# A recommendation tower on one core: whole-table subtractions, zeroing moved to ScalarE and DMA, and a copy moved forward

### What does this kernel compute?

```python
def reference(r_dense_proj, ids, tbl_0, ..., tbl_25, W_top1, b_top1, W_top2, b_top2, W_top3):
    e = jnp.stack([tbl_0[ids[:, 0]], ..., tbl_25[ids[:, 25]]], axis=1)          # (512, 26, 128)
    v = jnp.concatenate([r_dense_proj[:, None, :], e], axis=1)                 # (512, 27, 128)
    inter = jnp.einsum('bnd,bmd->bnm', v, v)[:, rows, cols]                    # 351 pairs, upper triangle
    h = jnp.concatenate([r_dense_proj, inter, r_dense_proj], axis=1)           # (512, 607)
    h = jnp.maximum(h @ W_top1 + b_top1, 0.0)                                  # (512, 512)
    h = jnp.maximum(h @ W_top2 + b_top2, 0.0)                                  # (512, 256)
    return h @ W_top3                                                          # (512, 1)
```

### What does the change do?

The low part of a table is subtracted in one instruction instead of two halves. VectorE's zeroing of the `xT` padding becomes a ScalarE copy from a zeroed tile; its zeroing of all of `gram` becomes four DMAs of zero rows into the padding alone. The first table comes in three pieces instead of four, two of them on SyncE's queue and one on ScalarE's; its ten one-hots are built in a row, and PE takes all its high parts, then the remaining id spreads, then all its low parts. The addition of the two dense weights comes after the last one-hot. ScalarE copies unit 12 ahead of the last gram copies of tile 2.

```diff
--- before.py
+++ after.py
@@ -83,7 +83,7 @@
         BUILT_TO.append(sum(PC[:p + 1]))
 
     LAST = NG - 1
-    PIECES = [(0, 2), (2, 5), (5, 8), (8, 10)]
+    PIECES = [(0, 2), (2, 5), (5, 10)]
     assert PC[0] == PIECES[-1][1]
     HALF = B // 2
     assert PC[LAST] % 2 == 0 and HOT_SLOTS[LAST] not in SLOT_COPIES
@@ -268,21 +268,21 @@
                 queue.dma_start(raw[0][a:e, 0, first:end], rows[a:e, first:end]).then_inc(first_in[piece], 16)
 
         def hi_done(j, half):
-            return 2 * j + half + 1 + (len(PIECES) - 2) if j > 0 else (2, 4)[half]
+            return len(PIECES) + 2 * (j - 1) + half + 1
 
         block = ctx.enter_context(nc.Block())
 
         @block.sync
         def _(sp):
             sp.dma_start(idx[:, 0, :], ids[:, 0, :]).then_inc(idx_first, 16)
+            load_first(sp, 0)
             load_first(sp, 1)
-            load_first(sp, 3)
             sp.dma_start(idx[:, 1:, :], ids[:, 1:, :]).then_inc(idx_rest, 16)
             load_tables(sp, 1)
             sp.dma_start(dense_s[:, :, :], dense[:, :, :]).then_inc(dense_in, 16)
...
-            sp.wait_ge(lo_ready, 2 * TABLES_TO[2])
+            sp.wait_ge(lo_ready, TABLES_TO[2])
             sp.dma_start(w1d[:, 0, :], w1[0:D, :]).then_inc(w1_in, 16)
             sp.dma_start(w1d[:, 1, :], w1[D + PAIRS:D + PAIRS + D, :]).then_inc(w1_in, 16)
             sp.dma_start(w1p[:, :, :], w1_pairs).then_inc(w1_in, 16)
@@ -291,6 +291,11 @@
                 sp.dma_start(b2s[:, :], b2.rearrange("(c p) -> p c", p=P)).then_inc(bias_in, 16)
                 sp.dma_start(w2s[:, :, :], w2.rearrange("(c p) n -> p c n", p=P)).then_inc(w2_in, 16)
                 sp.dma_start(w3s[:, :], w3.rearrange("(c p) o -> p (c o)", p=P)).then_inc(w2_in, 16)
+            sp.wait_ge(lo_ready, TABLES_TO[3])
+            for g in range(4):
+                rows = slice(QUAD * g + SLOTS, QUAD * g + QUAD)
+                sp.dma_start(gram[rows].rearrange("p r c b -> p r (c b)"), w1_pairs[rows, 0:2, :]
+                             ).then_inc(gram_zeroed, 16)
             sp.wait_ge(y_copied, TILES)
             sp.dma_start(y_out.rearrange("b o -> o b"), y_row[:, :]).then_inc(y_stored, 16)
             sp.wait_ge(y_stored, 16)
@@ -328,19 +333,19 @@
                     nc.tensor.matmul(ps_ids[j % AT_ONCE][0:RP, :], pick[:, j:j + 1].to_broadcast([RP, RP]), ids_r[:, :],
                                      start=True, stop=True).then_inc(ids_spread, 1)
 
-            def look_up_first(part, half):
+            def look_up_first(part):
                 n = PC[0]
-                for c in range(half * n // 2, half * n // 2 + n // 2):
+                for c in range(n):
                     if part is hi:
                         pe.wait_ge(one_hot_ready, c + 1)
                         pe.wait_ge(hi_ready, [i for i, (a, e) in enumerate(PIECES) if a <= c][-1] + 1)
-                    elif c == half * n // 2:
-                        pe.wait_ge(lo_ready, half + 1)
+                    elif c == 0:
+                        pe.wait_ge(lo_ready, 1)
                     last = nc.tensor.matmul(ps_big[:, 0, :], part_of(part, 0, 0, c), one_hot[:, c // 2, c % 2, :],
                                             start=(part is hi and c == 0), stop=(part is lo and c == n - 1))
                     if part is lo and c % 2 == 1 and c < n - 1:
                         last.then_inc(one_hot_used, 1)
-                if part is lo and half == 1:
+                if part is lo:
                     last.then_inc(group_sums, 1)
 
             def look_up(p):
@@ -351,7 +356,7 @@
                     pe.wait_ge(one_hot_ready, BUILT_TO[p - 1] + c + 1)
                     if c == 0:
                         pe.wait_ge(hi_ready, hi_done(TABLES_TO[p] - 1, 1))
-                        pe.wait_ge(lo_ready, 2 * TABLES_TO[p])
+                        pe.wait_ge(lo_ready, TABLES_TO[p])
                     hot = one_hot[:, (SLOT_AT[p] + c) % RING]
                     for i in range(len(HOT_GROUPS[p])):
                         for part in (hi, lo):
@@ -366,7 +371,7 @@
                 if half == 0:
                     pe.wait_ge(group_moved, LAST - 1)
                     pe.wait_ge(hi_ready, hi_done(NT - 1, 1))
-                    pe.wait_ge(lo_ready, 2 * NT)
+                    pe.wait_ge(lo_ready, NT)
                 n = PC[LAST]
                 for c in range(n):
                     built = half * n + c
@@ -484,12 +489,9 @@
             pe.wait_ge(still_ready, 1)
             stay_warm(ps_big[:, 0, :].rearrange("p (a b) -> p a b", b=P), 4)
             spread_ids(0, 5)
-            look_up_first(hi, 0)
-            look_up_first(lo, 0)
-            spread_ids(5, 8)
-            look_up_first(hi, 1)
-            spread_ids(8, NT)
-            look_up_first(lo, 1)
+            look_up_first(hi)
+            spread_ids(5, NT)
+            look_up_first(lo)
             pe.wait_ge(ident_ready, 1)
             transpose_dense()
             for p in range(1, LAST):
@@ -553,15 +555,13 @@
                         dst, src = half_slot(c)[:, 0:two], src[:, :, at]
                 nc.vector.tensor_scalar(dst, src, row, None, ALU.is_equal).then_inc(one_hot_ready, 1)
 
-            def take_lo(p, i, half):
+            def take_lo(p, i):
                 j = TABLES_TO[p] - len(HOT_GROUPS[p]) + i
-                n = PC[p] // 2
-                cs = slice(half * n, half * n + n)
-                dve.wait_ge(hi_ready, hi_done(j, half))
-                if p == 2 and i == half == 0:
+                dve.wait_ge(hi_ready, hi_done(j, 1) if p > 0 else len(PIECES))
+                if p == 2 and i == 0:
                     dve.wait_ge(group_sums, 1)
-                nc.vector.tensor_tensor(part_all(lo, p, i)[:, cs], raw[p][:, i, cs],
-                                        part_all(hi, p, i)[:, cs].bitcast(fp32), ALU.subtract).then_inc(lo_ready, 1)
+                nc.vector.tensor_tensor(part_all(lo, p, i), raw[p][:, i], part_all(hi, p, i).bitcast(fp32),
+                                        ALU.subtract).then_inc(lo_ready, 1)
 
             def take_unit(s):
                 dve.wait_ge(transposed, s + 1)
@@ -606,29 +606,17 @@
             dve.wait_ge(row_no_ready, 1)
 
             for c in range(PC[0]):
-                if c in (4, 8):
-                    take_lo(0, 0, c // 8)
                 build(0, c)
-            for c in range(PC[1]):
-                if c < 4:
-                    take_lo(1, c // 2, c % 2)
-                build(1, c)
-            nc.vector.memset(xT[:, :, SLOTS:], 0.0).then_inc(xT_padded, 1)
-            for p in range(2, NG):
-                build(p, 0)
-                for c in range(1, 2 * PC[p] if p == LAST else PC[p]):
-                    if c <= 2 * len(HOT_GROUPS[p]):
-                        take_lo(p, (c - 1) // 2, (c - 1) % 2)
-                    if p == LAST and c == PC[p] - 2:
-                        nc.vector.memset(gram[:], 0.0).then_inc(gram_zeroed, 1)
-                    if p == LAST and c == PC[p]:
-                        dve.wait_ge(w1_in, 48)
-                        nc.vector.tensor_tensor(w1d[:, 0, :], w1d[:, 0, :], w1d[:, 1, :], ALU.add
-                                                ).then_inc(w1d_added, 1)
+            take_lo(0, 0)
+            for p in range(1, NG):
+                for c in range(2 * PC[p] if p == LAST else PC[p]):
+                    if c in (1, 3)[:len(HOT_GROUPS[p])]:
+                        take_lo(p, c // 2)
                     build(p, c)
-
+            dve.wait_ge(w1_in, 48)
+            nc.vector.tensor_tensor(w1d[:, 0, :], w1d[:, 0, :], w1d[:, 1, :], ALU.add).then_inc(w1d_added, 1)
             dve.wait_ge(bias_in, 32)
-            dve.wait_ge(gram_zeroed, 1)
+            dve.wait_ge(gram_zeroed, 64)
             take_main(0, 0, LEFT)
             take_main(0, 0, RIGHT)
             take_main(0, 1, LEFT)
@@ -751,15 +739,16 @@
                 nc.scalar.activation(h2[:, 1, :], ps_h2(1), ACT.Relu, bias=b2s[:, 1:2]).then_inc(h2_act, 1)
 
             act.dma_start(ids_int[:, :], hot_ids).then_inc(ids_in, 16)
-            load_first(act, 0)
             load_first(act, 2)
             move_ids(0, 1)
             round_first(0)
             round_first(1)
-            move_ids(1, 3)
+            move_ids(1, 2)
             round_first(2)
-            round_first(3)
-            move_ids(3, 5)
+            move_ids(2, 5)
+            act.wait_ge(still_ready, 1)
+            copy(xT[:, :, SLOTS:], still[:, 0:QUAD - SLOTS].unsqueeze(1).to_broadcast([P, B, QUAD - SLOTS])
+                 ).then_inc(xT_padded, 1)
             round_hi(1)
             move_ids(5, 8)
             for p in range(NG):
@@ -773,7 +762,7 @@
                     take_unit(s)
 
             act.wait_ge(bias_in, 32)
-            act.wait_ge(gram_zeroed, 1)
+            act.wait_ge(gram_zeroed, 64)
             take_main(0, 2, LEFT)
             take_main(0, 2, RIGHT)
             take_main(0, 3, LEFT)
@@ -801,8 +790,8 @@
             relu1(1, 1)
```

(2 more changed lines are left out.)

### Where does the old version spend its time?

The page is one execution under the profiler, slowest core; times in us unless marked ns, Lnnn a source line. Parts: engine busy times, 40 slices in busy tenths (PEclk is TensorE's granted clock), DMA queues, the critical chain, the costliest instruction groups (busy, mean ns, idle before and its releaser), DMA issues.

```text
span 109.9 us, 2648 instructions
## 1 busy us (share of the span) xinstructions
PE 103.5 (94%) x1063; PEld 91.6 (83%) x1063; DVE 77.3 (70%) x179; ACT 58.0 (53%) x138; POOL 65.5 (60%) x68
## 2 busy tenths in 40 slices
PE   6879999949999999999999999999999899999992
PEld 6537888828888888899999999999989798999970
DVE  4299999999999999999916903965089421893121
ACT  0894747999429539152416853844065621663110
POOL 3787777877777777887877777777777100000000
PEclk9995899999999999999999999999999999999999
DMA  2999999999999982111112122222122100000000
GB/s 42 242 248 232 253 259 276 270 246 258 258 227 332 331 231 64 40 51 42 33 46 54 49 54 48 63 57 52 49 54 66 30 6 0 6 0 0 0 0 1
DMA packets 6576, 12.55 MB, mean 114 GB/s; under 512 B 2819, under 2 KB 3831, under 8 KB 6437
## 3 DMA queue, kind: packets, MB, share of 16 engines
q1 hardware_dynamic: 4314, 8.12, 29.1%
q0 software_dynamic: 1920, 3.94, 13.8%
q10 hardware_dynamic: 330, 0.34, 0.9%
HBM read 12.39 MB, written 0.00 MB: 113 GB/s over the span
## 4 chain that ended last, share of the span: by engine, by line
PE 73%; DVE 18%; ACT 4%; ACTq 2%; issue 1%; DVEq 0%
PE ps_big L358 20%; PE ps_big L427 14%; PE ps_m L451 13%; DVE one_hot L554 11%; PE ps_m L464 6%; DVE lo L563 6%; PE ps_t L405 5%; PE ps_m L378 5%; PE ps_big L378 4%; PE ps_m L449 4%; ACTq L268 1%; ACT L723 1%; PE ps_t L476 1%; PE ps_m L476 1%; ACT table_mem L253 1%
## 5 line engine op out<-in xcount | busy, mean ns | idle before, releaser
L315 POOL DMA_INDIRECT vecs<-in_tbl,idx x60 | 64.7, 1078 | 19.2 <-issue 18.0
L554 DVE TENSOR_SCALAR one_hot<-ids_b,row_no 125x1024 fp32r<-125x1024 int16 (+1 forms) x62 | 35.7, 621 | 2.1 <-ACT ids_b L723 2.1
L358 PE MATMUL ps_big<-one_hot,hi 125*128 125x512 f32 x64 | 25.3, 395 | 1.5 <-DVE lo L563 1.5
L358 PE MATMUL ps_big<-one_hot,lo 125*128 125x512 f32 x64 | 25.0, 390 | 0.0
L246 DVE COPY table_mem<-ps_big 30x128 f32<-30x128 f32 x32 | 9.0, 282 | 12.0 <-PE ps_big L427 11.4
L692 ACT CAST hi<-table_mem 125x512 fp32r<-125x512 f32 (+1 forms) x20 | 11.5, 642 | 11.1 <-PE ps_big L358 6.5
L451 PE MATMUL ps_m<-table_mem 128*128 128x128 f32 x128 | 16.9, 275 | 0.0
L427 PEld LDWEIGHTS ps_big<-xT 128*64 128x64 f32 x512 | 15.3, 138 | 0.7 <-issue 0.3
L427 PE MATMUL ps_big<-xT 128*64 128x54 f32 x512 | 15.8, 220 | 0.0
L563 DVE TENSOR_TENSOR lo<-table_mem,hi 125x512 fp32r<-125x512 f32 (+1 forms) x22 | 15.6, 710 | 0.0
L451 PEld LDWEIGHTS ps_m<-table_mem 128*128 128x128 f32 x128 | 15.6, 192 | 0.0
(11 more groups left out here) (62 smaller groups left out, 112.1 us busy)
## 6 DMA issues: line engine op xcount, KB each, us to landing
table_mem<-in_tbl SPq DMA_DIRECT2D x8, 448.0 KB
table_mem<-in_tbl SPq DMA_DIRECT2D x2, 560.0 KB
table_mem<-in_w_pairs SPq DMA_DIRECT2D x1, 1024.0 KB, 15.2
vecs<-in_tbl,idx POOLq DMA_INDIRECT x60, 2.9
table_mem<-in_W_top SPq DMA_DIRECT2D x2, 256.0 KB, 11.1
table_mem<-in_W_top SPq DMA_DIRECT2D x1, 512.0 KB, 13.9
table_mem<-in_tbl SPq DMA_DIRECT2D x8, 52.0 KB
dense_s<-in_dense SPq DMA_DIRECT2D x1, 256.0 KB, 7.9
```

Of the source, the lines that this page charges most:

```text
L315: nc.gpsimd.indirect_dma_start(vecs[:, t % 2, COLD.index(f), :], None, tables[f], bass.IndirectOffsetOnAxis(ap=idx[:, t, f:f + 1].bitcast( ...
L358: last = nc.tensor.matmul(ps_big[:, 2 * (p % 2) + i, :], part_of(part, p, i, c), hot[:, i, :], start=(c == 0 and part is hi), stop=(c == P ...
L554: nc.vector.tensor_scalar(dst, src, row, None, ALU.is_equal).then_inc(one_hot_ready, 1)
```

### How long did it take before?

| | before |
|---|---|
| median of 3 | 111.87 us (111.84 to 113.25) |
| profiled execution | 111.85 us |
| its span | 109.9 us |
| PE busy | 103.5 us (94%) |
| VectorE (DVE) busy | 77.3 us (70%) |
| ScalarE (ACT) busy | 58.0 us (53%) |
| GpSimd (POOL) busy | 65.5 us (60%) |
| mean granted clock of TensorE | 0.984 |

### What happened to the run time?

The edit cost 3.6% of the run time.

| | before | after |
|---|---|---|
| median | 111.88 us (4 executions) | 116.12 us (4 executions, 115.95 to 116.85) |
| ratio after / before | | 1.0361, 95% interval 1.0271 to 1.0452 |
| profiled execution | 111.85 us | 116.29 us |
| its span | 109.9 us | 114.5 us |
| GpSimd busy | 65.5 us | 67.8 us |

The account below looks back on a forecast made before the run. The prediction took the last gather, landing at 87.14 us, to bound PE's roughly 2.0 us gain to 0.5 us. With 0.5 us net from GpSimd, 111.9 - 0.5 - 0.5 = 110.9 us, range 109.9 to 111.9.

Parts of the forecast that it names:

- PE gains at the start and at unit 12: PE's own chain: 1.47 us wait before the second tables and 0.49 us before units 14 and 15 go, about 2.0 us.
- The last gather bounds what PE gains: Unit 15's transposes: last gather issued at 84.64 us, landed at 87.14 us, so an earlier PE gains only 0.5 us.
- The forecast's own sum: Whole kernel: 111.9 us less 0.5 us for PE and 0.5 us net for GpSimd, 110.9 us.
- 0.5 us net: GpSimd's gathers: up to 1.0 us back without the xT zeroing, against longer one-hot rows, counted as 0.5 us gained.
- 1.0 us back from the xT zeroing: Gather beside VectorE's xT zeroing: took 1.97 us against 0.95 undisturbed, so up to 1.0 us comes back.
- longer rows of one-hots: One-hot builds beside GpSimd's gathers: work against its gain; a gather beside ten took 2.47 us.
- The strongest way to end slower: Rows at the start and in the last group hold two gathers 1.5 us more together; end moves +1.0 us to 112.9.
- The slower case: End of the kernel: last gather lands near 88.6 us after held gathers, and the end moves by +1.0 us to 112.9.

### Why was the prediction wrong?

**The measured outcome and its main cause.** The kernel got slower, 111.88 to 116.12 us. Taking the zeroing of `gram` and the addition of the dense weights out of the last group left 17 small one-hots without a gap on VectorE, 45.83 to 52.64 us, and one gather on GpSimd beside them took 5.64 us instead of about 1. GpSimd starts each gather about 0.3 us behind the one before it, so the last was issued 2.19 us later, at 86.83 us; PE waited 3.08 us for it, and then ran at a granted clock of 0.50 and 0.69 for 8 us, which cost 2.8 us more in the profiled execution. The sum in the spans, about: 2.19 + 2.8 - 0.44 (unit 14's four transposes, now ahead of the wait) = 4.6 us; the spans differ by 114.5 - 109.9 = 4.6 us. Shown on the chip from three sides: with the row broken by the old zeroing and addition the rest of the change took 110.3 us at the median (113.7 us in one execution of four); with only the row made in the kernel before, every execution was longer, 113.4 to 117.5 us; and with the changed kernel's own order but short gaps in the row it took 110.1 us. That the clock's part comes from the wait is shown by zero matmuls that filled it: the last gather was still late (86.32 us), the clock stayed at 1.00, and the kernel took 113.8 us.

**PE gains at the start and at unit 12: right.** The forecast was about 2.0 us for PE's own chain. The wait of 1.47 us ahead of the second pair of tables went, and tile 0's dot products started 1.7 us sooner. With the row broken, unit 14's transposes stood at 84.97 us instead of 87.14 us, 2.2 us sooner.

**The last gather bounds what PE gains: right, and it decided the result.** The forecast said that unit 15 can't be transposed before the last gather, issued at 84.64 us, has landed, and that the end follows GpSimd's row of gathers. It does, in both directions: with the row broken the last gather was issued 1.1 us sooner than before, at 83.55 us, and PE still waited 0.53 us for it. The forecast's own sum with that measured gain in place of its 0.5 us, 111.9 - 0.5 - 1.1, gives 110.3 us, and 110.3 us was measured there.

**GpSimd's own change, "0.5 us net" gained: the step that failed.** GpSimd's last gather moved 2.19 us later instead of 0.5 us sooner. The forecast named both effects, 1.0 us back from the xT zeroing and longer rows of one-hots against it, and had seen the 2.47 us gather beside ten one-hots, but it set them against each other without a sum. It didn't count the new row: zeroing and addition leave the last group, so 17 stand in a row and not 10. The trace of before already gave a hint of the price: that gather ended at 55.60 us, 0.12 us behind the last one-hot at 55.48 us. In all four traces with a gather of over 2.4 us beside such a row it ended 0.12 to 0.13 us behind the row. If a gather can be held for a whole row, the worst price of this one is an estimate from its length, 6.81 + 0.12 - 0.94, about 6.0 us. The strongest way to end slower was priced at 1.5 us for rows at the start and in the last group together; the one in the last group alone cost 4.7 us on one gather. The account of the last group: before, the seven gathers issued from 43.53 to 53.13 us took 10.25 us, 3.7 us over 0.94 us each; after, the three issued from 42.37 to 47.13 us took 9.79 us, 7.0 us over. That is 3.3 us lost, less the 0.95 us that came back where the xT zeroing had slowed a gather, 2.35 us against the 2.19 us seen. The row at the start did little harm: the three gathers beside it and the subtraction behind it took 1.25, 1.28 and 2.19 us, against 1.25, 1.22 and 2.02 us before, 0.2 us more in all.

On this the Trainium skill has a passage, in "SBUF — State Buffer", section "SBUF: two separate sides": while VectorE runs an operation in a mode that uses both ports, "GPSIMD is locked out of the shared port pair and **cannot write the descriptors**" of a DMA that it issues. The section behind it in the same page of the Trainium skill, "A bandwidth-pool intuition that's wrong (but worth ruling out)", says that such a DMA is blocked until the end of VectorE's operation plus about 115 ns. The traces agree with the end of the wait: the long gathers ended 0.12 to 0.13 us behind VectorE's row in four kernels. They show neither ports nor descriptors, nor whether these one-hots run in such a mode. The page speaks of one operation; here a hold of 5.24 and 5.64 us went on over a dozen one-hots and ended with the row.

**What the wait does to PE's clock: not in the forecast.** The slower case moved the end by as much as the gather was late. A wait of 3.08 us cost PE the clock too: granted 0.50 for the next 2.6 us, 0.69 over the dot products. With zero matmuls filling the wait the clock stayed at 1.00, and the time fell from 116.1 to 113.8 us; up to 0.5 us of that may be an earlier last gather.

**What stays open.** Which of the gains at the start came from ScalarE's earlier ids, from the whole-table subtractions or from the removed zeroing wasn't run apart. The zeroing that moved to ScalarE isn't free there: its copy (1.06 us from 9.27 us) stands in the chain to PE's wait of 1.74 us for the first pair of tables. Nor is it shown why some gathers get through beside a long row (1.18 and 1.28 us beside ten) and others don't. Some of those, too, ended 0.12 us behind a one-hot, with the next one already running (in the kernel before a gather of 1.18 us at 52.83 us, a one-hot at 52.71 us), and the 2.26 us gather of the changed kernel ended 0.12 us behind the second of two one-hots (44.63 against 44.51 us), though a subtraction followed them without a gap. So an operation of another kind may let a gather in as a gap does; no run has that alone. It is open as well why beside six one-hots of 125x1024 no gather took over 1.02 us; and the executions with the row made in the kernel before spread over 4 us, so it isn't the same each time.

### What carries over to other kernels?

Before VectorE's work is packed tighter, look at what GpSimd does beside it: gathers that no engine waits for now may be the bound once the others move up, and a row of one-hots without a gap can hold one gather to the row's end. Price the bad case of such a row by its whole length, not by a mean. A few waits that leave VectorE short gaps cost it 0.9 us here and were worth 6 us; and a wait of some microseconds on PE is to be priced with the clock behind it.

### What did the runs show of the hardware that was not expected?

A gather that takes 0.94 us alone took 5.64 us beside 17 one-hots of 125x512, int16 to fp32r, in a row, and ended 0.13 us behind the last; beside the same 17 with short gaps (0.29 us once, 0.07 us twice) none of five took over 1.24 us. One wait of 3.08 us on TensorE was followed by 8.05 us of work that took 5.25 us at the full clock, while the wait of 1.74 us at 15 us had a granted clock of 1.00 behind it: from 15.22 us on, a group's 32 matmuls took 7.54 us, the same as the 32 matmuls of the next group before the change.
